# A two-layer tower on one core: embedding and attention in one block, products with the values for four units together, six exponential buffers

### Which function is being tuned?

```python
w_q = quantize_literati(weight, scales)          # sign of the weight times a scale per 128 columns
h = jnp.take(w_q, input_ids, axis=0)             # 2 x 1024 x 256

def _L0_attn_ref(x, Wq, Wk, Wv, Wo, bo):         # x = layernorm(h); 16 heads of 16
    ...
    s = jnp.einsum('bhtd,bhsd->bhts', q, k) / scale
    m = jnp.max(s, axis=-1, keepdims=True)
    e = jnp.exp(s - m)
    num = jnp.einsum('bhts,bhsd->bhtd', e, v)
    den = jnp.sum(e, axis=-1, keepdims=True) + EPS
    out = (num / den).transpose(0, 2, 1, 3).reshape(B, T, H * D)
    return out @ Wo.T + bo

h = h + _L0_attn_ref(_layernorm(h, axis=-1), ...)
h = h + _L0_ffn_ref(...)      # 8 experts, top 2, and a shared one
h = h + _L1_attn_ref(...)
h = h + _L1_ffn_ref(...)      # 8 experts, top 2
```

### Which lines change?

The embedding stage becomes a set of functions that the attention block calls first on each engine (`front[...]`), so that there is one block instead of two; some of its buffers move. Its statistics of a group are no longer taken one group ahead (`ahead=0`), and its splits come in another order. The GpSimd fill of KO becomes a DMA of ones, and the other fills stand ahead of the gather. In the attention, 26 instead of 32 score blocks are made ahead of the loop, so that the blocks of the loop go 26 ahead and the second half's maxima of the first iteration are completed in the loop; the load of the experts' weights is issued after the first max_rows, and the second max_rows after the loads and fills of iteration 0. The products with the values come four units together; the exponentials have six buffers.

```diff
-def norm_rows(nc, dve, link, mem, use, prepare, follow, xn_ready):
+def norm_rows(nc, dve, link, mem, use, prepare, follow, xn_ready, ahead=1):
...
-    statistics(0)
+    for c in range(ahead):
+        statistics(c)
     for c in range(NT // 4):
-        if c + 1 < NT // 4:
-            statistics(c + 1)
+        if c + ahead < NT // 4:
+            statistics(c + ahead)
         finish(c)
         follow(c)
...
+    SPLITS = ((), (0, 1), (2, 3, 4, 5), range(6, NP))
+    KEEPS = ((0, 1), (2, 3, 4, 5), (6, 7, 8, 9), range(10, NP))
...
+        sp.dma_start(mem.arena[KROWS:KMAX, mem.ko_at:mem.ko_at + 3 * HG * S // 2], io["ones"]).then_inc(ones_in, 16)
...
-            nc.gpsimd.memset(mem.KO[KROWS:KMAX, :, :, :], 1.0).then_inc(filled, 1)
...
+        norm_rows(nc, dve, link, mem, 0, embed, follow, xn_ready, ahead=0)
...
-                if n % 4 == 0:
-                    if c + 1 < 4:
-                        turn(c + 1)
-                    if c == 0:
-                        pe.wait_ge(w_in, 16 * 5)
-                    pe.wait_ge(xT_ready, 2 * c + 2)
+            if n == 0:
+                pe.wait_ge(w_in, 16 * 5)
+            if n % 4 == 0:
+                pe.wait_ge(xT_ready, 2 * c + 2)
+            if n % 4 == 2 and c + 1 < 4:
+                turn(c + 1)
...
+    LEAD = MH + 10
+    BATCH, TURN_OUT, NORMALISE, TURN_MAX = 4, 4, 4, 8
...
-
+            front["sync"](sp)
+            max_rows(0)
             sp.dma_start(mem.w1, io["w1"].rearrange("e p n -> p e n")).then_inc(mem.experts_in, 16)
-            max_rows(0)
-            max_rows(1)
             for it in range(NIT):
...
-                for G in (2 * it + 2, 2 * it + 3):
+                for G in (2 * it + 1, 2 * it + 2):
                     if G < 2 * NIT:
                         max_rows(G)
...
-                        if not (type(it) is int and U < 4):
-                            act.wait_ge(pv_done, U - 3)
+                        if not (type(it) is int and U < 6):
+                            act.wait_ge(pv_done, U - 5)
...
-                elif not (last and UH * qb + u >= 3):
-                    pe.wait_ge(ms_free, U + 2 * MH - 2)
+                elif not (last and UH * qb + u >= 2 * MH - LEAD + 3):
+                    pe.wait_ge(ms_free, U + LEAD - 2)
+                else:
+                    pe.wait_ge(exp_done, 2 * U - 4)
...
-                    for u0 in range(0, UH, 2):
-                        for u in (u0, u0 + 1):
+                    for u0 in range(0, UH, BATCH):
+                        if u0 == TURN_MAX and not (last and qb == 1):
+                            if not first:
+                                pe.wait_ge(norm_done, 2 * it + qb)
+                            turn_max(2 * it + qb + 1, 1 - qb, 7 - qb)
+                        if u0 == TURN_OUT and not first:
+                            turn_out(2 * it + qb - 1, 1 - qb)
+                        for u in range(u0, u0 + BATCH):
...
-                        times_v(it, s, qb, u0)
-                        times_v(it, s, qb, u0 + 1)
+                        for u in range(u0, u0 + BATCH):
+                            times_v(it, s, qb, u)
...
+            for n in range(LEAD):
+                if n >= 3:
+                    pe.wait_ge(ms_free, n - 2)
+                score_block(n // MH, 0, n % MH, first_pair(n))
+            turn_max(0, 0, 6)
             scores_t(0, 0, 0, 0)
...
-        mem.e = a.take(4 * 2 * N).rearrange("p (s n) -> p s n", s=4)
+        mem.e_at = a.at
+        mem.e = a.take(6 * 2 * N).rearrange("p (s n) -> p s n", s=6)
```

More of the change, by code:

```diff
@@ L203, in load_operands, with embed_qkv @@
         sp.dma_start(X[16 * j:16 * j + 16, it % 3, :, :], src).then_inc(mem.qk_in[it % 3], 16)
-def stage_embed_qkv(nc, mem, io, sem):
+def embed_qkv(nc, mem, io, sem):
     a = Arena(mem.arena, mem.free_at)
@@ L209, in stage_embed_qkv @@
     parts = a.take(4 * 3 * N // 2).bitcast(BF16).rearrange("p (s a n) -> p s a n", s=4, a=3)
+    a = Arena(mem.arena, mem.e_at)
     rest = a.take(2 * N).rearrange("p (s n) -> p s n", s=2)
@@ L217, in stage_embed_qkv @@
     qk_ps, v_ps, part1, rest_ok, part2, part3 = (sem("a_" + n) for n in ("qk_ps", "v_ps", "part1", "rest", "part2", "part3"))
-    filled = sem("a_filled")
+    filled, ones_in = sem("a_filled"), sem("a_ones_in")
     v_kept, h_ready = sem("a_v_kept"), sem("a_h")
@@ L221, in stage_embed_qkv @@
     NP = 16
[L223 to L258, removed]
-            nc.gpsimd.memset(mem.KO[KROWS:KMAX, :, :, :], 1.0).then_inc(filled, 1)
[L261 to L313, removed]
-                split(n)
[L315 to L347, removed]
-                first_and_second(n)
[L349 to L362, removed]
-                if n % 4 == 0:
-                    if c + 1 < 4:
-                        turn(c + 1)
-                    if c == 0:
-                        pe.wait_ge(w_in, 16 * 5)
-                    pe.wait_ge(xT_ready, 2 * c + 2)
-                if n >= 4:
-                    pe.wait_ge(rest_ok, n - 3)
-                for k in range(KD):
-                    ins = nc.tensor.matmul(mem.ps[:, n % 4, :], wqk[:, w, k, o * P:(o + 1) * P],
-                                           mem.xT[:, k, c * N:(c + 1) * N], start=(k == 0), stop=(k == KD - 1))
-                ins.then_inc(qk_ps, 1)
-                if n % 2 == 1:
-                    j = n // 2
-                    if j >= 2:
-                        pe.wait_ge(v_kept, j - 1)
-                    for i in (2 * j, 2 * j + 1):
-                        for k in range(KD):
-                            ins = nc.tensor.matmul(mem.ps[:, 4 + j % 2, (i % 2) * D:(i % 2 + 1) * D],
-                                                   mem.xT[:, k, i * P:(i + 1) * P], wv[:, k, :],
-                                                   start=(k == 0), stop=(k == KD - 1))
-                    ins.then_inc(v_ps, 1)
@@ new lines, in embed_qkv, with on_sync @@
+    SPLITS = ((), (0, 1), (2, 3, 4, 5), range(6, NP))
+    KEEPS = ((0, 1), (2, 3, 4, 5), (6, 7, 8, 9), range(10, NP))
+    def on_sync(sp):
+        sp.dma_start(mem.ids[:, :], io["ids"]).then_inc(ids_in, 16)
+        sp.dma_start(mem.const[:, :], io["const"]).then_inc(const_in, 16)
+        sp.dma_start(wqk[:, 0, :, :], io["wq"]).then_inc(w_in, 16)
+        sp.dma_start(wqk[:, 1, :, :], io["wk"]).then_inc(w_in, 16)
+        sp.dma_start(wv, io["wv"]).then_inc(w_in, 16)
+        sp.dma_start(mem.wo, io["wo"]).then_inc(w_in, 16)
+        sp.dma_start(mem.bo, io["bo"].partition_broadcast(P)).then_inc(w_in, 16)
+        sp.dma_start(mem.arena[KROWS:KMAX, mem.ko_at:mem.ko_at + 3 * HG * S // 2], io["ones"]).then_inc(ones_in, 16)
+        for n in range(NP):
+            c, w, o = n // 4, (n // 2) % 2, n % 2
+            sp.wait_ge(part3, n + 1)
+            b, t0 = c // 2, (c % 2) * N
+            dst = mem.qk_dram[w, :, b * D + o * P:b * D + (o + 1) * P, t0:t0 + N]
+            sp.dma_start(dst.rearrange("a p t -> p a t"), parts[:, n % 4, :, :]).then_inc(stored[n % 4], 16)
+            if n >= NP // 2:
+                if n == NP // 2:
+                    for i in range(4):
+                        sp.wait_ge(stored[i], 16 * NP // 8 + (16 if i == n % 4 else 0))
+                first = 3 * (n - NP // 2)
+                load_operands(sp, mem, first // 12, range(first % 12, first % 12 + 3))
+        for i in range(4):
+            sp.wait_ge(stored[i], 16 * NP // 4)
+        sp.wait_ge(const_in, 16)
+        sp.wait_ge(ones_in, 16)
+        sp.wait_ge(w_in, 16 * 5)
+        sp.wait_ge(v_ps, NP // 2)
+        sp.wait_ge(part3, NP)
@@ new lines, in on_gpsimd @@
+    def on_gpsimd(pool):
+        nc.gpsimd.memset(mem.vst[:, :, :, :, DH:DH + 1], 1.0).then_inc(filled, 1)
+        pool.wait_ge(filled, 1)
+        nc.gpsimd.memset(mem.vst[:, :, :, :, DH + 1:32], 0.0).then_inc(filled, 1)
+        pool.wait_ge(filled, 2)
+        nc.gpsimd.memset(mem.MP[:, :, :], 0.0).then_inc(filled, 1)
+        pool.wait_ge(ids_in, 16)
+        for i in range(NT):
+            nc.gpsimd.indirect_dma_start(
+                out=emb[:, i, :], out_offset=None, in_=io["tok"],
+                in_offset=bass.IndirectOffsetOnAxis(ap=mem.ids[:, i:i + 1].bitcast(U32), axis=0),
+                bounds_check=VOCAB - 1, oob_is_err=False).then_inc(mem.back[i // 4], 16)
@@ new lines, in on_vector, with embed, third_part, split @@
+    def on_vector(dve):
+        link = step_counter(dve, step)
+        dve.wait_ge(const_in, 16)
+        nc.vector.tensor_copy(mem.ident_bf[:, :], mem.ident)
+        nc.vector.memset(mem.ones_bf[:, :], 1.0)
+        nc.vector.memset(mem.zero_bf[:, :], 0.0)
+        nc.vector.memset(mem.ones[:, :], 1.0)
+        nc.vector.tensor_copy(mem.tri_bf[:, :], mem.const[:, K_TRI:K_TRI + P])
+        def embed(c):
+            g = slice(4 * c, 4 * c + 4)
+            dve.wait_ge(mem.back[c], 64)
+            nc.vector.tensor_scalar(sc2[:, g, :], emb[:, g, D:D + 2], 1e-8, 2.0, ALU.max, ALU.mult).then_inc(h_ready, 1)
```

(180 more changed lines are left out.)

3 lines of the change are left out of this document (2 added, 1 removed).

### Where does the old version spend its time?

The page is one execution under the profiler, slowest core; times in us unless marked ns, Lnnn a source line. Parts: engine busy times, 40 slices in busy tenths (PEclk is TensorE's granted clock), DMA queues, the critical chain, the costliest instruction groups (busy, mean ns, idle before and its releaser), DMA issues. The chain is left out here.

```text
span 1444.1 us, 22065 instructions
## 1 busy us (share of the span) xinstructions
PE 1228.5 (85%) x7532; PEld 744.2 (52%) x7533; DVE 716.0 (50%) x1307; ACT 491.6 (34%) x958; POOL 263.1 (18%) x258
## 2 busy tenths in 40 slices
PE   0768999999999997959992797952999999999996
PEld 0431232322223225535551332432999999999995
DVE  6539678887888505526664768673111111111111
ACT  0330677776676772113331363210111111111110
POOL 7000300000000001542234100003122222222211
PEclk9985899999999997979996798965999999999999
DMA  3173811330330004122226000145566666676661
GB/s 103 65 197 132 200 23 25 46 45 4 46 46 2 2 3 156 59 85 85 77 79 212 17 1 1 75 161 197 199 229 224 207 228 221 205 230 220 206 226 34
DMA packets 57944, 165.08 MB, mean 114 GB/s; under 512 B 8430, under 2 KB 38318, under 8 KB 51600
## 3 DMA queue, kind: packets, MB, share of 16 engines
q1 hardware_dynamic: 46208, 142.81, 31.3%
q0 software_dynamic: 11664, 21.32, 6.5%
HBM read 133.83 MB, written 31.20 MB: 114 GB/s over the span
## 5 line engine op out<-in xcount | busy, mean ns | idle before, releaser
L543 DVE TENSOR_REDUCE NM<-banks 128x1 f32<-128x1024 f32 x256 | 301.4, 1219 | 81.9 <-PE banks L588 81.8
L521 ACT ACTIVATE arena<-banks 128x512 f32<-128x512 f32 x512 | 268.9, 600 | 112.8 <-PE banks L621 112.7
L1427 PE MATMUL banks<-arena 128*128 128x128 f32 x2496 | 287.6, 276 | 1.2 <-DVE arena L1368 1.2
L1427 PEld LDWEIGHTS banks<-arena 128*128 128x128 f32 x2496 | 284.4, 193 | 1.4 <-ACT arena L1320 1.4
L588 PE MATMUL banks<-arena 96*128 96x512 bf16 x512 | 172.9, 414 | 15.6 <-PEq L223 12.5
L1453 PE MATMUL banks<-arena 128*128 x780 | 182.4, 381 | 2.5 <-DVE arena L1388 1.1
L1368 DVE TENSOR_TENSOR arena<-arena,banks 128x1024 f32<-128x1024 f32 x39 | 47.7, 1222 | 265.4 <-PE banks L1427 265.4
L621 PE MATMUL banks<-arena 99*128 99x512 bf16 x512 | 153.0, 386 | 11.0 <-DVE NM L543 9.2
L1453 PEld LDWEIGHTS banks<-arena 128*128 128x128 f32 x780 | 142.1, 190 | 21.7 <-issue 5.6
L630 PE MATMUL banks<-arena 128*32 128x512 f32 x1024 | 147.9, 612 | 0.0
L1320 ACT ACTIVATE arena<-banks 128x256 f32<-128x256 f32 x78 | 29.5, 378 | 291.0 <-PE banks L1408 291.0
(11 more groups left out here) (188 smaller groups left out, 1168.7 us busy)
## 6 DMA issues: line engine op xcount, KB each, us to landing
arena<-in_gu SPq DMA_DIRECT2D x39, 2048.0 KB, 7.7
arena<-qk_parts SPq DMA_DIRECT2D x96, 128.0 KB, 6.3
arena<-in_dn SPq DMA_DIRECT2D x8, 1024.0 KB, 11.7
qk_parts<-arena SPq DMA_DIRECT2D x16, 384.0 KB, 2.5
rows<-const SPq DMA_DIRECT2D x1, 5304.0 KB, 23.6
arena<-rows SPq DMA_DIRECT2D x39, 136.0 KB, 2.1
arena<-in_w SPq DMA_DIRECT2D x1, 4608.0 KB, 14.3
arena<-parts SPq DMA_DIRECT2D x8, 512.0 KB, 8.6
```

Source lines behind the costliest of these rows:

```text
L521: nc.scalar.activation(mem.e[:, u % 4, j * N:(j + 1) * N], mem.ps[:, pair_of(unit_mod(s, qb, u)).start + j, :], ACT.Exp).then_inc(exp_done, 1)
L543: nc.vector.tensor_reduce(mem.NM[:, qb, mb:mb + 1], mem.ps[:, pair, :], AX.XY, ALU.max, negate=True).then_inc(ms_free, 1)
L1427: ins = nc.tensor.matmul(at, mem.gu[:, p, k, f * P:(f + 1) * P], xgT[:, p, k, :], start=(k == 0), stop=(k == KD - 1))
```

### What were the times without the change?

| what | value |
|---|---|
| median of 3 runs | 1440.16 us |
| the profiled execution, own time | 1445.97 us |
| its span | 1444.1 us |
| TensorE busy | 1228.5 us (85%) |
| VectorE busy | 716.0 us (50%) |
| ScalarE busy | 491.6 us (34%) |
| row maxima, L543, x256 | 301.4 us busy, 1219 ns each |
| exponentials, L521, x512 | 268.9 us busy, 600 ns each |
| products with the values, L630, x1024 records | 147.9 us busy, 612 ns each |
| load of the experts' first weights (4608 KB) | 14.3 us from issue to landing |
| fill of the routing rows in DRAM (5304 KB) | 23.6 us from issue to landing |
| GpSimd fill of three rows of KO, L260 | 10.33 us, from 25.97 us |

### What was expected?

The prediction took a chain to bound the kernel ahead of the loop, and waits for VectorE's maxima to slow the loop. 1440 - 41 + 36 + 3 + 20 = 1458; it predicted 1456 us, range 1422 to 1472.

### What happened to the run time?

The edit cost 0.91% of the run time.

The kernel after takes 1453.43 us (median of 4 runs, 1452.51 to 1455.35) against 1440.58 us before: a ratio of 1.0091, 95% interval 1.0078 to 1.0104, so 12.9 us slower. The profiled execution spans 1451.6 us against 1444.1; that of before ran 5 us over the median of its kernel, so the two traces differ by less than the medians do.

What follows compares the result with a forecast made beforehand.

Steps and rivals of the forecast that it cites:

- The pitch: In the loop, value products four units together: 6.5 us against 5.88 for four units, 36 us over 57 batches.
- The last iteration: In the loop's last iteration, products four units together: some 3 us more.
- The stall: At unit 16: second maxima queue behind weights, loads and fills, land some 47 us into the loop, wanted at 26; 20 us.
- Ahead of the loop: Before the loop: first projection at 19 us, no gap between blocks, six score blocks fewer; loop starts about 41 us earlier.
- The rival: In the loop: longer TensorE bursts hide the maxima, four units stay at 5.88 us, about 1420 us; faster by over 0.2%: 0.28.

### Why was the prediction right?

**The sum.** The prediction added three terms to 1440 us: 41 us off ahead of the loop, 36 and 3 us on in the loop for products of four units together, 20 us of stall for the second maxima. The sum was 1458 and the forecast 1456; measured were 1453.4 us, 12.9 more than before. All three mechanisms are there at nearly their sizes, 43.2, 36.8 and 17.15 us in the traces. Each came out 2 to 3 us on the fast side, so no term hides the error of another.

**The main cause of the slower time** is that the products with the values of four units go out together while only three pairs of PSUM banks rotate. The scores of a batch's fourth and fifth unit need the pairs whose maxima belong to its first and second unit, so TensorE waits for two maxima of 1.2 us inside each batch, and VectorE, done with its last maximum 1.3 us into the burst of products, idles 1.7 us after it. Four units take 6.32 us instead of 5.77. Put alone into the kernel before, this part took it from 1441.8 to 1476.0 us; with it alone taken out of the kernel after, 1453.4 went to 1420.7 us. With maxima cut to half their columns a plain batch of four units took 5.71 us, no more than two batches of two, so there the maxima are the whole cost. That three pairs are the limit follows from the waits in the kernel and in the trace; no run has more pairs.

**The pitch.** The prediction put four units at 6.5 us against 5.88 before, a difference of 0.62 us in 57 batches; a plain batch measured 6.32 against 5.77, or 0.55. The fifth unit's scores went 3.48 us after the first ones (3.5 forecast), the products at 4.45 (4.6) for 1.86 us (1.9). The 2.94 us of the pair of units that the prediction read held a transpose of maxima; the usual pitch is 2.89. That the loop still lost 36.8 us has a term that was not foreseen. In one batch of each half VectorE also normalises the half before, and its three operations stand between the two maxima that TensorE waits for. Together with the transposes of the output that now fall into the same batch, it takes 8.02 us, 1.70 more than a plain one, where before the same work made two pairs of units 0.43 and 0.90 us longer. So a half of 16 units takes 27.02 instead of 24.48 us, which is 2.54 rather than 4 x 0.55 = 2.2. Over the loop the smaller pitch makes some 4 us less than forecast and this term some 5 us more; that the two cancel is luck.

**The last iteration** was put at 3 us more and came to 0.2: from the last products of the iteration before to the last copy it is 42.1 us after and 41.9 before. Where no maxima are taken, bursts of four stand 4.57 us apart in the kernel after and bursts of two 2.61 (5.22 for four) before, so four together is 0.65 us faster there. That makes up for the six units whose score blocks and maxima moved into this iteration. It is the same mechanism from the other side: without maxima the larger batch pays.

**The stall.** The prediction said that the second maxima would queue behind the experts' weights, the operand loads and the fills, land some 47 us into the loop and be wanted at 26, 20 us of stall. They were wanted at 25.1 us, and their load released unit 16 at 42.3 us, after a wait of 17.15 us. With the large transfers issued behind the small ones the wait was gone and the time, taken against before on the same chip, 18 us lower. Part of the mechanism was not foreseen: most of the delay was not in the queue but ahead of it. SyncE was 25 us in the issue of a fill and issued the small store 17.2 us late; behind the fills it then landed in 6.7 us instead of 1.4. The trace of before could have told it, for there the same issue had held SyncE for 16.79 us.

**Ahead of the loop** 41 us were forecast and 43.2 measured. The first projection starts 19.0 us earlier, the pieces from there to their last product take 7.4 us less, the gap before the first score block is 1.6 instead of 12.5 us, and from that block to the loop it is 32.7 instead of 38.6 us, for six blocks fewer and a wait of 4.25 us for the first maxima's round trip. No run separates the parts that bring this: the order of the statistics, the fill that is gone, the joined block. With the two costs taken out together the time was 1401.1 us, 40.7 us under before. The first projection came at 21.5 us, not at the 19 of the forecast: the embedding rows of the first group reached VectorE at 12.22 instead of 10.39 us. The first projections also ran long (6.74 us where the same work took 5.61), at a granted clock of 1.00 in both traces; why stays open.

**The rival** in the prediction said that the longer bursts would hide the maxima, for about 1420 us. It fails because TensorE waits for maxima inside the batch, before the burst is reached, and when the burst comes VectorE has little more than one of its four maxima left. By chance 1420.7 us is what the kernel takes with two units together.

### What carries over to other kernels?

Before work is batched on one engine, count the rotating buffers between it and the others: a batch longer than the rotation can put the consumer's latency inside the batch and leave the consumer idle around the burst. Here that cost 0.55 us for each four units. More buffers further down did not help: six of exponentials went with the waits for three pairs of banks. Issue a small transfer that the critical path waits for ahead of megabytes that nobody needs yet, and look in the trace of before at how long the issuing engine stands in an issue, as well as at the queue.

### What did the runs show of the hardware?

A DMA issue can hold its engine for long: SyncE stood 25.00 us in the issue of a 136 KB fill behind 4608 KB of weights, twelve operand loads of 128 KB and the 5304 KB fill, 16.79 us in the kernel before, where the weights were long issued and the operand loads and the large fill stood ahead, and 11.21 us where only the large fill had just been issued. A GpSimd fill of only three partitions (3x12288 bf16) took 10.33 us, and two of VectorE's 128x4 operations ended only with it (9.56 and 9.48 us), while a BATCH_NORM_AGGREGATE ran beside it. And bursts of products are hardly cheaper per unit when made longer: 1.00 us for two units from their start to the next scores, 1.86 us for four. By these two numbers the saving would be 9 us over 64 batches (an estimate), if nothing had to wait.
